# Layer-0 MLP with centred rows, ScalarE norm, early quantised h and pairs of tiles

**Trace summary.** The page is one execution under the profiler, slowest core; times in us unless marked ns, Lnnn a source line. Parts: engine busy times, 40 slices in busy tenths (PEclk is TensorE's granted clock), DMA queues, the critical chain, the costliest instruction groups (busy, mean ns, idle before and its releaser), DMA issues. The chain is left out here.

```text
span 831.6 us, 9656 instructions
## 1 busy us (share of the span) xinstructions
PE 604.0 (73%) x2406; PEld 373.9 (45%) x2406; DVE 605.0 (73%) x1167; ACT 322.8 (39%) x662; POOL 288.0 (35%) x257
## 2 busy tenths in 40 slices
PE   3377758998974356666657489998577994999960
PEld 3122224554531234343433234443276463999960
DVE  7499949999970487778786489999488753455535
ACT  2254541444433133322332255554255221455530
POOL 4143345899973000000000011010032574466650
PEclk9999978999995578887887789999855897899995
DMA  5292043433420522243000000000010012233216
GB/s 151 73 174 59 0 151 102 122 119 114 127 76 0 177 89 89 89 140 100 0 0 0 26 13 26 13 0 0 26 52 0 20 51 62 77 97 98 73 40 202
DMA packets 70798, 58.82 MB, mean 71 GB/s; under 512 B 7425, under 2 KB 59105, under 8 KB 70753
## 3 DMA queue, kind: packets, MB, share of 16 engines
q1 hardware_dynamic: 51344, 44.59, 18.2%
q10 hardware_dynamic: 16336, 7.39, 4.9%
q0 software_dynamic: 3072, 6.31, 2.3%
HBM read 38.83 MB, written 14.73 MB: 64 GB/s over the span
## 5 line engine op out<-in xcount | busy, mean ns | idle before, releaser
L169 POOL TENSOR_TENSOR s_n_rstd<-s_n_ve,s_n_half 128x4 f32<-128x4 f32 x32 | 34.0, 1061 | 253.4 <-DVE s_n_ve L165 253.4
L1917 POOL DMA_INDIRECT routed_rows_dram<-s_o,s_token x64 | 61.2, 957 | 47.0 <-issue 30.0
L846 DVE TENSOR_TENSOR_SCAN s_state<-arena,psum 128x1024 f32<-128x1024 f32 x32 | 73.1, 2283 | 0.8
L1830 PE MATMUL psum<-s_xT,s_w 128*128 128x128 f32 x512 | 69.5, 280 | 0.1
L790 PE MATMUL psum<-s_prod,centre 128*128 128x512 f32 x128 | 63.9, 623 | 3.7 <-POOL s_prod L719 3.6
L1830 PEld LDWEIGHTS psum<-s_xT,s_w 128*128 128x128 f32 x512 | 63.9, 196 | 0.5 <-DVE s_w L1892 0.5
L1077 PE MATMUL psum<-gu,s_hqT 128*128 128x352 f32 x64 | 36.8, 668 | 36.5 <-DVE s_hid L1142 30.2
L719 POOL TENSOR_TENSOR s_prod<-s_rs,s_state 128x1024 f32<-128x1024 f32 x24 | 56.9, 2372 | 16.2 <-DVE s_state L846 14.0
L1306 PE MATMUL psum<-s_us,w_bc 128*128 128x512 f32 x128 | 60.0, 616 | 2.4 <-ACT s_th L1426 2.4
L623 PE MATMUL psum<-s_mixed,w 128*128 128x512 f32 x80 | 44.7, 693 | 16.1 <-DVE s_mixed L539 16.1
L768 PE MATMUL psum<-s_upper,pick 128*128 128x512 f32 x80 | 40.4, 506 | 15.5 <-DVE s_state L846 9.0
(11 more groups left out here) (234 smaller groups left out, 1445.4 us busy)
## 6 DMA issues: line engine op xcount, KB each, us to landing
s_rs<-r_rows_dram SPq DMA_DIRECT2D x48, 256.0 KB, 3.5
s_xs<-X SPq DMA_DIRECT2D x18, 256.0 KB, 2.3
s_xt<-sorted_rows_dram SPq DMA_DIRECT2D x8, 516.0 KB, 4.1
arena<-L_ffn_routed_gate_w_dram SPq DMA_DIRECT2D x8, 512.0 KB, 3.9
arena<-n_L_ffn_routed_up_w_dram SPq DMA_DIRECT2D x8, 512.0 KB, 4.8
arena<-L_ffn_routed_down_w_dram SPq DMA_DIRECT2D x16, 256.0 KB, 5.3
sorted_rows_dram<-empty ACTq DMA_DIRECT2D x1, 2128.5 KB, 28.6
s_x<-in_L_attn_x_dram SPq DMA_DIRECT2D x8, 256.0 KB, 3.0
```

Of the source, the lines that this page charges most:

```text
L846: dve.tensor_tensor_scan(flat(st[:, g % 3]), flat(decay[:, g // NQ % 2]), flat(V[g % 2]), 0.0, ALU.mult, ALU.add).then_inc(s_st, 1)
L1830: mm = pe.matmul(GU[n % 4][:, c * P:(c + 1) * P], w[:, n % 2, c * P:(c + 1) * P], xT[:, n % 2, :], start=True, stop=True)
L1917: pool.indirect_dma_start(routed_rows, bass.IndirectOffsetOnAxis(ap=token[:, g % 2, n % GROUP:n % GROUP + 1], axis=0), o[:, n % RING, :], ...
```

**Starting point.**

| | before |
|---|---|
| median of three runs | 831.77 us |
| profiled execution: time / span | 833.36 / 831.6 us |
| mean granted TensorE clock | 0.864 |
| VectorE / TensorE busy, whole span | 605.0 / 604.0 us |
| ScalarE / GpSimd busy, whole span | 322.8 / 288.0 us |
| 262 to 475 us: TensorE / VectorE / ScalarE busy | 123.74 / 150.31 / 62.88 us |

**Task.**

```python
def fp4_quant_dequant(x):                 # blocks of 16 along the last dim
    scale = jnp.maximum(jnp.max(jnp.abs(xb), axis=-1, keepdims=True) / 6.0, 1e-12)
    idx = jnp.searchsorted(_MID, jnp.abs(xb / scale))
    return (_GRID[idx] * jnp.sign(xn) * scale).reshape(shape)
fp4_linear = lambda x, w: einsum('bsk,nk->bsn', fp4_quant_dequant(x), fp4_quant_dequant(w))
...
h = _layernorm(x, axis=-1) * (1 + cb) + sb                   # 4096 tokens x 128
hidden = _silu(fp4_linear(h, w_gate)) * fp4_linear(h, w_up)  # 4096 x 352
x = x + gb * fp4_linear(hidden, w_down)
```

**Change tried.** The first turn becomes a matmul by `level`, the identity minus 1/128, so that PSUM holds centred rows. ScalarE squares them with an accumulated sum, GpSimd makes rstd (one more small operation), and ScalarE scales the centred rows by it. The DMA copies of X and the ScalarE copy of turned h go; VectorE reads turned h in PSUM. Gate, up, SiLU and product take two tiles at a time, the maximum of hidden all four. h is quantised up to three blocks ahead, and turned hidden is made at the end of an engine's step, before the next block's gate and up. Blocks are unrolled, block 0 has an order of its own, and all expert loads are issued at the start.

```diff
-        bn = BlockNorm(nc, sb, sem, k, X, (bank[0], bank[0]), bank[1], k["mod"][0], SB_, CB)
-        H, G, U, TURN, DOWN = bank[2], (bank[3], bank[4]), (bank[5], bank[6]), (bank[3], bank[4], bank[5]), bank[7]
+        XT, XH, H, DOWN = bank[0], bank[1], bank[2], bank[7]
+        G, U, TURN = k["psum"][:, 3:5, 0:FF], k["psum"][:, 5:7, 0:FF], bank[3:6]
...
             def _(sp):
-                bn.sp_copies(sp, load_experts)
+                for j in range(NB):
...

             def _(pool):
-                        norm.pool_rstd(pool, j + 2, u)
+                    pool.tensor_scalar(ss[:, j % 2, :], ss[:, j % 2, :], 1.0 / D, LN_EPS, ALU.mult, ALU.add).then_inc(s_ve, 1)
+                    pool.wait_ge(s_ve, j + 1)
+                    pool.tensor_tensor(rstd[:, j % 2, :], ss[:, j % 2, :], half[:], ALU.pow).then_inc(s_rstd, 1)
...
             def _(pe):
+                def turn_x(j):
...
+                        mm = pe.matmul(XT[:, col(t)], X[:, j * BLK + t * P:j * BLK + (t + 1) * P], level[:], start=True, stop=True)
+                def turn_hq(j):
+                    pe.wait_ge(s_hq, j + 1)
+                    pe.wait_ge(s_h, min(j + 2, NB))
+                        last = pe.transpose(XH[:, col(t)], hq[:, col(t)], k["ident"][:])
+                def gate_up(j, p):
+                    if p == 0:
+                        pe.wait_ge(s_hqT, j + 1)
+                        if j >= 2:
+                            pe.wait_ge(s_hidT, (j - 1) * 3)
+                    if j or p:
+                        pe.wait_ge(s_hid, j * 2 + p)
+                    for t in range(2):
+                        x = hqT[:, col(2 * p + t)]
+                        pe.matmul(G[:, t, :], x, k["gu0"][:, 0:FF], start=True, stop=True)
+                        mm = pe.matmul(U[:, t, :], x, k["gu0"][:, FF:2 * FF], start=True, stop=True)
+                def turn_hidden(j):
+                    pe.wait_ge(s_hidq, j + 1)
+                    pe.wait_ge(s_hid, min(j * 2 + 4, NB * 2))
...
-                    if more == 2:
-                        bn.pe_turn_x(pe, j + 2, u, i + 1)
-                    if behind:
-                        down(j - 1, j * nt + nt + 2)
-                    if more:
-                        turn_hq(j + 1)
-                        gate_up(j + 1, u if more == 2 else None)
+                for j in range(NB + 1):
+                        gate_up(j + 1, 0)
+                        down(j - 1)
+                        turn_xhat(j + 3)
+                        turn_hq(j + 2)
+                        gate_up(j + 1, 1)
+                        turn_h(j + 3)
+                        turn_x(j + 4)
+                        turn_hidden(j)
...
             def _(dve):
+                dve.scalar_tensor_tensor(out=level[:], in0=k["ones"][:], scalar=-1.0 / D, in1=k["ident"][:],
+                                         op0=ALU.mult, op1=ALU.add).then_inc(s_level, 1)
+                def hidden(j, p):
+                    dve.wait_ge(s_sg, j * 2 + p + 1)
+                    dve.tensor_tensor(pair(hid, p), U, sg[:], ALU.mult).then_inc(s_hid, 1)
...
+                h_divided(0)
+                h_rounded(0)
+                h_divided(1)
+                h_rounded(1)
+                hidden(0, 0)
+                hidden(0, 1)
+                largest(0)
+                h_divided(2)
+                for j in range(NB + 1):
+                        divided(j)
+                        h_rounded(j + 2)
+                        hidden(j + 1, 0)
+                        rounded(j)
+                        hidden(j + 1, 1)
+                        residual(j - 1)
+                        largest(j + 1)
+                        h_divided(j + 3)
...
             def _(act):
+                        last = act.activation(junk[:, col(t)], XT[:, col(t)], ACT.Square, accum_out=ss[:, j % 2, t:t + 1])
+                        last = act.activation(xhat[:, col(t)], XT[:, col(t)], ACT.Copy, scale=rstd[:, j % 2, t:t + 1])
-                    act.activation(ht[:], H[:], ACT.Copy).then_inc(s_htok, 1)
+                    act.activation(sg[:], G, ACT.Silu).then_inc(s_sg, 1)
...
+                for j in range(NB + 1):
+                        magnitude(j)
+                        silu(j + 1, 0)
+                        modulate(j + 3)
+                        silu(j + 1, 1)
+                        copy_hq(j + 2)
+                        squares(j + 4)
+                        copy_hidden(j)
+                        magnitude_h(j + 3)
+                        normalise(j + 4)
```

More of the change, by code:

```diff
@@ L997, in mlp0 @@
         sem = ctx.enter_context(phase_semaphores(nc, "s3_"))
-        bn = BlockNorm(nc, sb, sem, k, X, (bank[0], bank[0]), bank[1], k["mod"][0], SB_, CB)
-        norm = bn.norm
-        h, ht, hq, hqT = (sb(n, [P, BLK]) for n in ("h", "ht", "hq", "hqT"))
+        level = sb("level", [P, P])
+        half = sb("half", [P, TILES])
+        junk, ss, rstd = sb("junk", [P, BLK]), sb("ss", [P, 2, TILES]), sb("rstd", [P, 2, TILES])
+        xhat, h, hq, hqT = (sb(n, [P, BLK]) for n in ("xhat", "h", "hq", "hqT"))
         sg = sb("sg", [P, 2, FF])
@@ L1007, in mlp0 @@
         quant_hid = Quantise(quant_buffers(sb, "q", TILES * FF), TILES * FF, hidq[:])
-        s_w = sem("experts_loaded")
-        s_ht, s_htok, s_hmax, s_hscale, s_hinv, s_hdiv, s_habs, s_hadd, s_hsub, s_hq, s_hqt, s_hqT = (sem(n) for n in (
-            "h_turned", "turned_h_kept", "h_largest", "h_scale", "h_inverse", "h_divided", "h_magnitude", "h_added", "h_subtracted",
+        s_w, s_level, s_half = sem("experts_loaded"), sem("level_made"), sem("half_set")
+        s_xt, s_ss, s_ve, s_rstd, s_xhat, s_xht, s_h, s_ht = (sem(n) for n in (
+            "x_centred", "squares_summed", "variance_ready", "rstd_ready", "xhat_ready", "xhat_turned", "h_ready", "h_turned"))
+        s_hmax, s_hscale, s_hinv, s_hdiv, s_habs, s_hadd, s_hsub, s_hq, s_hqt, s_hqT = (sem(n) for n in (
+            "h_largest", "h_scale", "h_inverse", "h_divided", "h_magnitude", "h_added", "h_subtracted",
             "h_quantised", "hq_turned", "hqT_ready"))
@@ L1015, in mlp0 @@
         s_hidt, s_hidT, s_down, s_X = (sem(n) for n in ("hidden_turned", "hiddenT_ready", "down_product", "residual_done"))
-        H, G, U, TURN, DOWN = bank[2], (bank[3], bank[4]), (bank[5], bank[6]), (bank[3], bank[4], bank[5]), bank[7]
-        nt = TILES
+        XT, XH, H, DOWN = bank[0], bank[1], bank[2], bank[7]
+        G, U, TURN = k["psum"][:, 3:5, 0:FF], k["psum"][:, 5:7, 0:FF], bank[3:6]
+        pair = lambda ap, p: ap[:, 2 * p * FF:2 * (p + 1) * FF].rearrange("p (t f) -> p t f", t=2)
+        col = lambda t: slice(t * P, (t + 1) * P)
+        mod = k["mod"][0]
         with nc.Block() as block:
@@ L1037, in _, with turn_xhat @@
             def _(pool):
[L1038 to L1043, removed]
-                    if more == 2:
-                        norm.pool_rstd(pool, j + 2, u)
-                lagged(pool, main, lambda j, u, i: None)
+                pool.memset(half[:], -0.5).then_inc(s_half, 1)
+                pool.wait_ge(s_half, 1)
+                for j in range(NB):
+                    pool.wait_ge(s_ss, j + 1)
+                    if j >= 2:
+                        pool.wait_ge(s_xhat, j - 1)
+                    pool.tensor_scalar(ss[:, j % 2, :], ss[:, j % 2, :], 1.0 / D, LN_EPS, ALU.mult, ALU.add).then_inc(s_ve, 1)
+                    pool.wait_ge(s_ve, j + 1)
+                    pool.tensor_tensor(rstd[:, j % 2, :], ss[:, j % 2, :], half[:], ALU.pow).then_inc(s_rstd, 1)
             @block.tensor
             def _(pe):
-                def turn_h(j):
[L1051 to L1055, removed]
+                def turn_x(j):
+                    if j == 0:
+                        pe.wait_ge(s_level, 1)
+                    else:
+                        pe.wait_ge(s_xhat, j)
+                    for t in range(TILES):
+                        mm = pe.matmul(XT[:, col(t)], X[:, j * BLK + t * P:j * BLK + (t + 1) * P], level[:], start=True, stop=True)
+                    mm.then_inc(s_xt, 1)
+                def turn_xhat(j):
+                    pe.wait_ge(s_xhat, j + 1)
+                    if j >= 2:
+                        pe.wait_ge(s_hqT, j - 1)
+                    if j:
+                        pe.wait_ge(s_h, j)
+                    for t in range(TILES):
+                        last = pe.transpose(XH[:, col(t)], xhat[:, col(t)], k["ident"][:])
+                    last.then_inc(s_xht, 1)
+                def turn_h(j):
+                    pe.wait_ge(s_h, j + 1)
+                    if j:
+                        pe.wait_ge(s_hdiv, j)
+                    for t in range(TILES):
+                        last = pe.transpose(H[:, col(t)], h[:, col(t)], k["ident"][:])
                     last.then_inc(s_ht, 1)
@@ L1060, in turn_hq @@
                     pe.wait_ge(s_hq, j + 1)
-                    for t in range(nt):
```

(215 more changed lines are left out.)

15 lines of the change are left out of this document (5 added, 10 removed).

**Effect.** New time over old: 0.9523, so faster.

The kernel after took 792.24 us, median of four runs (791.61 to 792.69), against 831.77 us before: ratio 0.9523, 95% interval 0.9506 to 0.9539. The forecast was 799 us, range 790 to 813 us.

The account below looks back on a forecast made before the run. The prediction took VectorE's order of work in the layer-0 MLP as the bound. From 832 us it took 31 us for eight blocks and 2 us for the opening and last blocks together: 799 us, range 790 to 813 us.

Parts of the forecast that it names:

- VectorE's order sets the pace: Layer-0 MLP, 269.5 to about 471 us: the order of work on VectorE was taken to set the time.
- VectorE is busy nearly 20 us of a block: Layer-0 MLP: VectorE's groups fill nearly 20 of 21.7 us a block; about 4 us leave, 16 to 16.5 us stay.
- The norm's share: Work leaving VectorE per block: normalising 1.6 us, statistics 1.1 us, aggregation and epsilon an estimated 0.7 us.
- Joining tiles: VectorE, per block: about 0.3 us saved of the four 352-wide products and 0.4 us of the four maxima.
- A step took 21.7 us: Layer-0 MLP before the change: one block, from the turn of h at 295.02 to the next at 316.71.
- The second pair's gate, up and SiLU would hold VectorE: Each MLP block: they follow the first pair's product; about 19 us a block, 16.8 at full clock, 17.8 taken.
- Eight blocks of 3.9 us: Layer-0 MLP: each block 3.9 us shorter at a period of 17.8 us, 31 us in eight blocks.
- 5 us more from the last blocks: End of the MLP stage: the last blocks gain about 5 us, having no h left to quantise.
- The opening loses 3 us: Start of the MLP stage, block 0: VectorE quantises block 1 before the first products, costing 3 us.
- The sum: Whole kernel: 832 - 31 - 2 = 799 us, range 790 to 813 us.
- ScalarE has room: MLP blocks: ScalarE, a third busy, takes an estimated 3 us of squares and scaling and drops a 0.6 us copy.
- The slower side: ScalarE's semaphore chain holds VectorE back over 4.5 us a block: period 22.2 us, time 836 us; slower given 0.03.

**Why the prediction was right in direction and short in size.**

The change made the kernel 39.5 us faster (831.77 to 792.24 us); 33 us were forecast. **The main cause is that VectorE's waits went, by a new order of work; the second is that its norm work went.** In the seven steps between its divide of the first hidden block and that of the last, VectorE stood still 31.3 us before and 5.9 us after, and worked 119.3 us before and 99.2 us after. With the norm put back on VectorE and the rest of the change kept, the kernel took 804.4 us, so all but the norm is worth 27.4 us; with the norm moved alone (and the blocks unrolled) it took 820.1 us, 11.7 us. In the new order, putting the two products of a block side by side again, behind the rounding, cost 32.4 us (824.6 us, one run) with the same instructions.

Point by point:

- *VectorE's order sets the pace.* Right; in the middle of the stage after the change it is busy 45.09 of 46.12 us.
- *VectorE is busy nearly 20 us of a block, about 4 us of that leave, 16 to 16.5 us stay.* Mis-sized at the start: in the stretch of 21.7 us that was read it worked 17.7 us, and in the steady steps 18.3 us. 3.2 us left and 15.0 stayed, so about 1.2 us too much was kept. The norm's share was 2.8 us and not 3.4, as four normalisings of 0.40 us stand side by side and take 1.36 us. Joining tiles came near its 0.7 us: products and maxima took 28.2 us in the seven steps before and 23.7 after, 0.6 us a step. But most of that is the placing side by side and not the joining: undoing all pairs left the time at 791.5 us, as neighbouring short instructions overlapped (four maxima of 0.51 us took 1.79 us).
- *A step took 21.7 us.* That was read from the first two blocks. Four later steps averaged 22.6 us, but the last two were shorter, and all seven averaged 21.5 us, so this did little to the sum.
- *The second pair's gate, up and SiLU would hold VectorE, so a step of 17.8 us.* This is the step that failed, together with the 1.2 us of work above: the new step measured 15.4 us. It was priced at 16.8 us with the full clock and 19 us with the low one, and the clock was assumed to go on changing. In the first step, with these matmuls at the low clock, the second product waited 1.57 us, and the step, which has no residual to add, took 16.4 us (306.07 to 322.45). The next four took 15.4 us with no wait there and the granted clock at 1.00. The rounding passes between the two products are 4.9 us long, and gate, up and SiLU need 3.3 us at full clock (343.03 to 346.36), so they are hidden.
- *Eight blocks of 3.9 us, and 5 us more from the last blocks.* There are seven steps between eight blocks, and the last two gained 6.8 and 4.2 us as part of them. 36 us were forecast for both; the seven steps gained 45.5 us, and what follows the last divide lost 1.4 us, as the down product ran at 4.33 us instead of 2.96 us behind it.
- *The opening loses 3 us.* It lost 1.8 us.
- *The sum.* The errors worked against each other, and that is partly luck: with 15.4 us in the place of 17.8 us the same sum over eight blocks gives about 780 us, 12 us too low.
- *ScalarE has room, and its chain of small operations is the danger.* It has room: 24.28 of 46.12 us busy, and its squares (0.28 us each, with 0.21 us for reading the sum) stood in no wait of VectorE. The slower side, 836 us, did not come.
- *The credit.* The forecast counted nearly all of 3.9 us a step as work removed. The share was wrong: by the trace 4.0 of 7.2 us a step were waits, and by the runs 27.4 of the 39.5 us came without moving the norm. The norm moved alone in the old order took 14.6 us of work out of the seven steps but added 2.9 us of waiting, because normalising had covered ScalarE's magnitude, and VectorE then waited 1.44 us there.

The first step after the change, where the second product still waited:

```profile
311.69 1.38 PE L1092 MATMUL psum<-gu,s_hqT 128*128 128x352 f32 x2
...
317.10 0.89 DVE L1171 TENSOR_TENSOR s_hid<-psum,s_sg 128x704 f32<-128x704 f32 x1 [1.57 <-ACT s_sg L1268]
```

Why the order needed both its parts, the products placed around the rounding and h quantised blocks ahead: the placement alone, in the old order, brought 10.9 us (820.1 against 831.1 us). There the waits moved to the first two tiles, whose gate and up could not start before h of that same block was rounded (1.25 and 0.66 us), and 0.69 us stayed in the rounding of h; VectorE still stood still 19.4 us in the seven steps. In the new order, with h ready blocks ahead, these three waits are gone, and even with the norm on VectorE it stood still only 6.8 us. The new order with the norm moved but the products together took 824.6 us, so without that placement it does not pay. That the look-ahead makes the rest of the difference is read from these waits; it was not run by itself, and the copies, the unrolling and the earlier expert loads changed with it.

**What to carry to other kernels.**

When one engine waits for a chain through others (product, matmul, activation, product), look for a long independent stretch in its own order and put it between the two ends of the chain; then make sure that the chain's inputs were ready a block earlier, or the wait only moves to the chain's first link. Price work taken off the bound engine by what remains of its waits: an operation that covers another engine's latency gives back less than its length. Read a period from the middle of a stage, and count how often an operation stands in the steady steps before multiplying.

**What the runs showed of the hardware.**

TensorE's clock was highest in the two kernels where VectorE waited least, though it does not follow the waits in every kernel. Over 326 to 385 us its granted clock was 1.00 after the change, 0.94 with single tiles, 0.88 with the norm back on VectorE, 0.86 with the norm moved alone, and 0.83 before, with the placement alone and with the two products together. Before the change TensorE stood still 4.99 us ahead of the gate matmuls at 357.55, and a pair of them then took 1.54 us; it takes 0.76 us at the full clock. The levels are 1.2 and 2.4 GHz. That the clock drops to half when the array has been idle is also what the Trainium skill says in "TensorE: Matmul & The Clock Gate", Part 1; these traces agree in the direction. What the clock was worth here stays small once the order hides the matmuls: in the first step after the change, at the low clock, VectorE waited 1.57 us, and the kernel with single tiles took the same time at 0.94 as the kernel after at 1.00 (791.5 and 792.2 us).

VectorE's short instructions overlap. Two 352-wide products with no wait between them took 0.95 us where one alone is recorded as 0.52 us, and one 704-wide product 0.887 us, so a pair saved 0.06 us. The Trainium skill, "VectorE: DVE Perf Modes", The TRN2 errata, gives (N + 151) / 0.96 ns for an f32 add of two tensors. Used as an estimate for the operations here it makes 1408 elements 1624 ns, and the divide took 1625 ns; it makes 704 elements 891 ns, and the product, one of whose operands lies in PSUM, took 887 ns. From two singles (1048 ns by the same estimate) one would expect a pair to save 0.16 us. The same page, "Two Vector instructions with no wait between them", says that a held instruction starts only when every earlier Vector instruction has finished; by its rule these two products are not held, and the 0.95 us agrees with that.
